# Order of quantization in the expert phase, and order, data types and tables of the routing, in a six-part transformer kernel

## What was changed

In the expert phase one line: the piece is quantized first in VectorE's slot and not last. In the routing: moments, roots and shifts are taken for four tiles at once and not for two; norm is one tile a step; the turn of a tile is put a step ahead of the router's product of the tile before; the counting products use bf16 one-hots, ones and triangle; the lead of the second routing over the attention's projection grows from 3 steps to 5; the scatter is issued tile by tile. The zeros go ahead of each expert's region, in one early transfer, and the last tile of an expert ends at its last row, so that it overlaps the tile before it. No transfers write padding at the end. The tables that follow from this are computed by fewer and wider instructions. The diff, cut:

```diff
@@ expert_phase, VectorE
-            pipeline(dve, SLOTS, [(0, take_bias), (2, finish), (3, norm)] + ([(0, quantize_weights)] if fp4 else []),
+            pipeline(dve, SLOTS, ([(0, quantize_weights)] if fp4 else []) + [(0, take_bias), (2, finish), (3, norm)],
                      loop=False)
@@ route_phase
-    J = 3 if after_attention else 0
+    J = 5 if after_attention else 0
+    STEPS = 2 * EXPERTS
-        onehot = two("onehot", [P, G, EXPERTS])
+        onehot = two("onehot", [P, G, EXPERTS], BF16)
@@ SyncE
-            sp.dma_start(st.sorted_x[EXPERTS * REGION:, :].rearrange("(j p) d -> p j d", p=P),
-                         st.zeros[:].unsqueeze(1).broadcast_to([P, EXPERTS - 1, D])).then_inc(loaded, 16)
+            sp.dma_start(st.sorted_x.rearrange("(e r) d -> r e d", r=REGION)[0:P, :, :],
+                         st.zeros[:].unsqueeze(1).broadcast_to([P, EXPERTS, D])).then_inc(loaded, 16)
@@ VectorE
             def measure(t, p):
...
+                dve.memset(c.pause, 0.0)
+                for j in range(G):
+                    ins = dve.bn_stats(stats[i][:, j, :], st.X[:, t + j, :])
+                c.link(ins)
+                dve.memset(c.pause, 0.0)
+                for j in range(G):
+                    ins = dve.bn_aggr(moments[i][:, j, :], stats[i][:, j, :])
+                c.link(ins)
+                c.done(dve.tensor_scalar(moments[i][:, :, 1], moments[i][:, :, 1], LN_EPS, None, ALU.add))
...
-                     [(J, measure, 2), (J + 2, take_shift, 2), (J + 8, choose, 4), (J + 10, put, 4)], unroll=4, loop=False)
+                     [(J + 12, put, 4), (J, measure, 4), (J + 2, take_shift, 4), (J + 10, choose, 4)], unroll=4, loop=False)
-            q = Chain(dve, tabled, 25).at(0)
+            q = Chain(dve, tabled, TABLED).at(0)
...
+            q.link(dve.tensor_tensor(slot_after[:], each(st.slot_f[:], SLOTS), over(slot_at[:], SLOTS), ALU.is_ge))
+            q.done(dve.tensor_reduce(whichf[:], slot_after[:, EXPERTS:STEPS - 1, :].rearrange("p e s -> p s e"), AX.X, ALU.add))
+            q.link(dve.tensor_tensor(slot_jump[:], slot_after[:], over(slot_step[:], SLOTS), ALU.mult))
+            q.link(dve.tensor_reduce(rowf[:], slot_jump[:].rearrange("p e s -> p s e"), AX.X, ALU.add))
...
@@ ScalarE
-                     [(J + 3, evacuate), (J + 2, norm, 2)], unroll=4, loop=False)
+                     [(J + 5, evacuate), (J + 4, norm)], unroll=4, loop=False)
@@ GpSimd
-            pipeline(pool, TILES, [(J, root, 2), (J + 10, scatter, 4)], unroll=4, loop=False)
-
-            pool.wait_ge(padded, 2)
-            for e in range(EXPERTS):
-                pool.indirect_dma_start(st.sorted_x[:, :], bass.IndirectOffsetOnAxis(ap=pad_slot[:, e:e + 1], axis=0),
-                                        st.zeros[:], None).then_inc(scattered, 16)
-            pool.wait_ge(scattered, 16 * (TILES + EXPERTS))
+            pipeline(pool, TILES, [(J, root, 4), (J + 12, scatter)], unroll=4, loop=False)
+            pool.wait_ge(scattered, 16 * TILES)
@@ TensorE
-                mm = pe.matmul(psN[:, 0:GE], st.upper[:], oh[:].rearrange("p j e -> p (j e)"), start=True, stop=False,
+                mm = pe.matmul(psN[:, 0:GE], st.upper_bf[:], oh[:].rearrange("p j e -> p (j e)"), start=True, stop=False,
...
-                     [(J + 9, count_up, 4), (J + 4, router), (J + 3, turn)], unroll=4, loop=False)
-
-            pe.wait_ge(placed, PLACED * NG)
-            pe.matmul(psN[:, GE:GE + EXPERTS], st.ones[:], before[NG % 2][:], start=True, stop=True).then_inc(counted, 1)
+                     [(J + 5, turn), (J + 11, count_up, 4), (J + 6, router)], unroll=4, loop=False)
+
+            if after_attention:
+                pe.wait_ge(joined, TILES)
+            pe.matmul(psA[0][:, 0:EXPERTS], st.ones[:], before[NG % 2][:], start=True, stop=True).then_inc(counted, 1)
```

More of the change, by code:

```diff
@@ L41 @@
 SROWS = HD * len(QROWS)
-REGION = TOKENS + P
+REGION = P + TOKENS
 def pipeline(eng, n, stages, unroll=2, loop=True):
@@ L158, in _ @@
             pool.memset(st.ones[:], 1.0).then_inc(made, 1)
-            pool.memset(st.upper[:], 1.0).then_inc(made, 1)
+            pool.memset(st.ones_bf[:], 1.0).then_inc(made, 1)
+            pool.memset(st.upper_bf[:], 1.0).then_inc(made, 1)
             pool.memset(st.hide_k_after_q[:], 0.0).then_inc(made, 1)
@@ L163, in _ @@
             pool.iota(st.slot_i[:], pattern=[[1, SLOTS]], base=0, channel_multiplier=0).then_inc(made, 1)
+            pool.iota(st.start_i[:], pattern=[[P, TILES]], base=0, channel_multiplier=0).then_inc(made, 1)
+            pool.iota(st.row_i[:], pattern=[[P, SLOTS]], base=P, channel_multiplier=0).then_inc(made, 1)
             pool.iota(st.late_i[:], pattern=[[0, 4], [-1, EXPERTS]], base=EXPERTS, channel_multiplier=0).then_inc(made, 1)
-            pool.iota(st.region_i[:], pattern=[[0, 4], [REGION, EXPERTS]], base=-1, channel_multiplier=0).then_inc(made, 1)
-            pool.iota(st.pad_i[:], pattern=[[REGION, EXPERTS]], base=0, channel_multiplier=1).then_inc(made, 1)
-            pool.wait_ge(made, 11)
+            pool.iota(st.region_i[:], pattern=[[0, 4], [REGION, EXPERTS]], base=P - 1, channel_multiplier=0).then_inc(made, 1)
+            pool.iota(st.last_i[:], pattern=[[REGION, EXPERTS]], base=0, channel_multiplier=0).then_inc(made, 1)
+            pool.iota(st.next_i[:], pattern=[[REGION, EXPERTS]], base=REGION, channel_multiplier=0).then_inc(made, 1)
+            pool.wait_ge(made, 15)
             for m in (st.ident, st.ident_bf):
@@ L170, in _ @@
                                    pattern=[[-1, P]], channel_multiplier=1).then_inc(made, 1)
-            pool.affine_select(out=st.upper[:], in_=st.upper[:], compare_op=ALU.is_ge, fill=0.0, base=0,
+            pool.affine_select(out=st.upper_bf[:], in_=st.upper_bf[:], compare_op=ALU.is_ge, fill=0.0, base=0,
                                pattern=[[1, P]], channel_multiplier=-1).then_inc(made, 1)
@@ L176, in _ @@
                                fill=NEG, base=0, pattern=[[-1, P]], channel_multiplier=1).then_inc(made, 1)
-            for to, of in ((st.slot_f, st.slot_i), (st.late_f, st.late_i), (st.region_f, st.region_i), (st.pad_f, st.pad_i)):
+            for to, of in ((st.slot_f, st.slot_i), (st.start_f, st.start_i), (st.row_f, st.row_i), (st.late_f, st.late_i),
+                           (st.region_f, st.region_i), (st.last_f, st.last_i), (st.next_f, st.next_i)):
                 pool.tensor_copy(to[:], of[:]).then_inc(made, 1)
-            pool.wait_ge(made, 19)
+            pool.wait_ge(made, 26)
         @block.vector
@@ L188, in route_phase @@
 def route_phase(nc, st, sem, tag, after_attention):
-    names = ("yturned yevac projected joined moment rooted shifted normed turned evacuated logit choice counted "
-             "ranked placed padded tabled scattered halved").split()
+    names = "yturned yevac projected joined moment rooted shifted normed turned evacuated logit choice counted ranked placed tabled scattered halved".split()
     (yturned, yevac, projected, joined, moment, rooted, shifted, normed, turned, evacuated, logit, choice, counted,
-     ranked, placed, padded, tabled, scattered, halved) = (sem(tag + n) for n in names)
-    MOMENTS, CHOICE, HIT, PLACED = 3, 7, 2, 4
+     ranked, placed, tabled, scattered, halved) = (sem(tag + n) for n in names)
+    MOMENTS, CHOICE, HIT, PLACED, TABLED = 3, 7, 2, 4, 21
     G = 4
@@ L206, in route_phase @@
         two = lambda n, s, d=F32: [sb(f"{n}{i}", s, d) for i in (0, 1)]
-        stats, moments = two("stats", [P, 2, 6]), two("moments", [P, 2, 2])
-        rstd, shift = two("rstd", [P, 2]), two("shift", [P, 2])
+        stats, moments = two("stats", [P, G, 6]), two("moments", [P, G, 2])
+        rstd, shift = two("rstd", [P, G]), two("shift", [P, G])
         xnT, yT = two("xnT", [P, KD, P]), two("yT", [P, KD, P])
@@ L215, in route_phase @@
         place = sb("place", [P, TILES])
-        beyond = sb("beyond", [P, EXPERTS - 1, TILES])
-        pad_place, pad_slot = sb("pad_place", [P, EXPERTS]), sb("pad_slot", [P, EXPERTS], U32)
-        tile_start = sb("tile_start", [P, TILES])
         filled = sb("filled", [P, EXPERTS, TILES])
-        tiles_of, skip = sb("tiles_of", [P, EXPERTS]), sb("skip", [P, EXPERTS])
-        first = sb("first", [P, EXPERTS + 1])
-        whichf, jump, rowf = sb("whichf", [P, SLOTS]), sb("jump", [P, EXPERTS, SLOTS]), sb("rowf", [P, SLOTS])
+        tiles_of, first = sb("tiles_of", [P, EXPERTS]), sb("first", [P, EXPERTS])
+        slot_at, slot_step = sb("slot_at", [P, STEPS]), sb("slot_step", [P, STEPS])
+        place_at, place_step = sb("place_at", [P, STEPS]), sb("place_step", [P, STEPS])
+        slot_after, slot_jump = sb("slot_after", [P, STEPS, SLOTS]), sb("slot_jump", [P, STEPS, SLOTS])
+        place_after = sb("place_after", [P, STEPS, TILES])
+        whichf, rowf, resultf = sb("whichf", [P, SLOTS]), sb("rowf", [P, SLOTS]), sb("resultf", [P, TILES])
         XN = st.V
@@ L253, in _ @@
         def _(dve):
```

(109 more changed lines are left out.)

## The computation

```python
x = x + 0.5 * experts(layernorm(x))      # route to 1 of 4 experts, gelu, down projection, layer norm
x = x + attention(layernorm(x))          # causal, 16 heads
x = x + 0.5 * experts(layernorm(x))      # the same weights again
x = x + 0.5 * fp4_ffn(layernorm(x))      # gate, up and down weights in blockwise FP4
x = x + linear_attention(layernorm(x))
x = x + 0.5 * fp4_ffn(layernorm(x))

def experts(x):
    expert_idx = argmax(x @ W_router)                    # first of equal ones
    h = gelu(x @ W1[expert_idx] + b1[expert_idx])
    return layer_norm(h @ Wo + bo + x) * gamma + beta
def fp4_quant_dequant(w):                                # blocks of 16
    scale = max(max(abs(block)) / 6, 1e-12)
    return nearest_of_grid(block / scale) * scale
```

## The kernel as it stood

| | before |
|---|---|
| median of three runs | 2456.76 us (2456.46 to 2456.95) |
| the profiled execution's own time | 2456.01 us |
| its span | 2454.3 us |
| TensorE matmul busy | 2098.6 us, 86% |
| VectorE busy | 1456.1 us, 59% |
| ScalarE busy | 1022.0 us, 42% |
| GpSimd busy | 934.0 us, 38% |
| mean granted TensorE clock, share of full speed | 0.935 |

### One profiled run, no edit

One profiled execution on the slowest core, in us unless ns is written; L12 is line 12 of the kernel. 1 busy time (PEld: TensorE's weight loads), 2 busy tenths in 40 slices (PEclk: granted clock), 3 DMA queues, 4 the chain that ended last, 5 costly groups with the idle time before them and its releaser, 6 DMA issues. The chain is left out here.

```text
span 2454.3 us, 42217 instructions
## 1 busy us (share of the span) xinstructions
PE 2098.6 (86%) x13729; PEld 1456.6 (59%) x13729; DVE 1456.1 (59%) x4048; ACT 1022.0 (42%) x2367; POOL 934.0 (38%) x1160
## 2 busy tenths in 40 slices
PE   7599994969999999894566798599997999879996
PEld 6499992524444444474555697366665666556674
DVE  4222235678888888253333322799966766488883
ACT  3233332416666666541111232233334666533431
POOL 5322227511111121151111133666645666455552
PEclk9999997969999999986787899799998999989998
DMA  4355553454433331113222354200000000000002
GB/s 153 111 194 194 194 170 96 155 99 56 59 53 53 53 53 27 37 61 124 95 93 93 106 202 136 62 13 17 4 1 1 2 2 2 2 1 0 0 1 69
DMA packets 101903, 174.51 MB, mean 71 GB/s; under 512 B 14768, under 2 KB 66256, under 8 KB 101712
## 3 DMA queue, kind: packets, MB, share of 16 engines
q1 hardware_dynamic: 95184, 154.27, 23.5%
q0 software_dynamic: 6528, 17.83, 2.3%
HBM read 136.01 MB, written 35.78 MB: 70 GB/s over the span
## 5 line engine op out<-in xcount | busy, mean ns | idle before, releaser
L1083 DVE TENSOR_REDUCE a_part_max<-a_psS 128x1 f32<-128x512 f32 (+3 forms) x608 | 362.4, 654 | 76.6 <-PE a_psS L1011 68.1
L1139 ACT ACTIVATE a_PT<-a_psE 128x512 f32<-128x512 f32 (+1 forms) x608 | 309.1, 584 | 189.2 <-PE a_psE L1025 172.3
L570 PE MATMUL e_psH<-e_xsT,e_w 128*128 128x128 f32 x2240 | 291.5, 294 | 0.0
L570 PEld LDWEIGHTS e_psH<-e_xsT,e_w 128*128 128x128 f32 x2240 | 287.6, 211 | 0.1
L621 DVE TENSOR_TENSOR e_y<-e_psY,e_xr 128x256 f32<-128x256 f32 x70 | 29.7, 425 | 409.6 <-PE e_psY L579 405.4
L1005 PE MATMUL a_psS<-a_sk,a_sq 96*128 96x512 bf16 (+3 forms) x768 | 234.0, 341 | 23.7 <-DMA a_sk<-qk_parts 19.8
L579 PE MATMUL e_psY<-wo_moe,e_gT 128*128 128x256 f32 x1120 | 253.0, 379 | 0.0
L644 POOL TENSOR_TENSOR e_rstd<-e_moments,minus_half 128x1 f32<-128x1 f32 x70 | 45.1, 645 | 543.3 <-DVE e_moments L122 543.3
L986 POOL TENSOR_SCALAR_AFFINE_SELECT a_PT<-a_PT 128x512 f32<-128x512 f32 x128 | 81.2, 635 | 419.3 <-ACT a_PT L1139 419.3
L601 ACT ACTIVATE e_gT<-e_psH,e_bias 128x128 f32<-128x128 f32 x560 | 159.4, 368 | 163.5 <-PE e_psH L570 161.9
L1025 PE MATMUL a_psE<-a_sq,a_sk 98*128 98x512 bf16 (+3 forms) x768 | 224.3, 329 | 2.5 <-ACT a_PT L1139 1.4
(11 more groups left out here) (283 smaller groups left out, 3946.2 us busy)
## 6 DMA issues: line engine op xcount, KB each, us to landing
e_w<-w_in SPq DMA_DIRECT2D x70, 1024.0 KB, 5.0
a_sq<-qk_parts SPq DMA_DIRECT2D x96, 128.0 KB, 4.5
a_sk<-qk_parts SPq DMA_DIRECT2D x96, 128.0 KB, 7.5
e_xs<-sorted_x SPq DMA_DIRECT2D x70, 128.0 KB, 2.0
e_xr<-sorted_x SPq DMA_DIRECT2D x70, 128.0 KB, 4.2
sorted_y<-e_yo SPq DMA_DIRECT2D x70, 128.0 KB
X<-x_in SPq DMA_DIRECT2D x8, 512.0 KB, 6.4
qk_parts<-q_hi SPq DMA_DIRECT2D x32, 128.0 KB, 1.7
```

Source lines behind the costliest of these rows:

```text
L570: mm = pe.matmul(psH[p][:, n * P:(n + 1) * P], w1[p][:, k, n * P:(n + 1) * P], xsT[p][:, k, :], start=k == 0, stop=k == KD - 1)
L1083: dve.tensor_reduce(part_max[:, c, h0:h0 + heads, qt], psS[place % RING][:, 0:heads * n].rearrange("p (h k) -> p h k", h=heads), AX.X, ALU ...
L1139: act.activation(PT[kt % 2][:, h0:h0 + heads, q0:q0 + n], psE[e % RING][:, 0:heads * n].rearrange("p (h q) -> p h q", h=heads), ACT.Exp, s ...
```

## Expected

The prediction took TensorE to bound both places changed. It summed 128 us (second expert phase), 12 (first routing with padding) and 8 (second routing with padding) to 148 off 2456.8: 2309 us, range 2294 to 2332.

## Timing with the edit

Change in run time: -6.7%.

The changed kernel took 2291.89 us, median of four runs (2291.06 to 2292.76), against 2456.61 us before: 164.7 us less, a ratio of 0.933 with a 95% interval of 0.9314 to 0.9346. The profiled execution's span is 2290.9 us, and its mean granted clock 0.956.

A forecast was written before the change was run, and what follows sets the result against it.

The forecast's parts named there:

- The main cause: Second expert phase: with the piece quantized first in VectorE's slot, TensorE stops waiting for it; 128 us saved.
- about 1 us per group of four tiles, 8 us, in the first routing: First routing: turning a tile ahead and bf16 counting products together save about 1 us per group, 8 us.
- The turn ahead of the router: Routing: turning a tile ahead hides the router's wait for a PSUM copy; part of about 1 us a group.
- The counts: Routing: bf16 halves the counting products, 1.42 us for six in f32; part of about 1 us a group.
- The second routing: Second routing: 4 us from turn and counts, as projections fill TensorE and the pipeline starts later, plus 4 us padding.
- The padding: End of each routing: four padding transfers, 1.26 us apart, go; 4 us each, as VectorE's tables end soon after.
- The way to end slower: Pieces still arrive late, TensorE's wait stays whole, deeper routing pipelines and wider tables cost 8 us: 2465 us; chance 0.02.

## Review

### Why the prediction was right in kind and too small

The prediction was 2309 us, 2294 to 2332; the kernel took 2291.89 us, 164.7 us less than before and 2 us under the range.

**The main cause is the one forecast.** 133.3 of the 164.7 us come from the second expert phase (412.5 to 279.2 us), and the one line that puts the piece first in VectorE's slot takes 132.2 us off the kernel before when it is changed alone. Two engines waited for each other in turn: VectorE's finish (add the residual, measure) waited for the down projection, the last work of TensorE's slot; a piece of the FP4 weights was quantized behind finish; TensorE's next slot began with the turn of that piece and waited 6.16 us. With the piece ahead of finish, whether first or second in the slot, VectorE quantizes it in the time, 9.7 us a slot, in which it used to wait. With the piece ahead of norm but still behind finish the kernel took 2411.86 us, and TensorE still waited 5.31 us for each piece.

**That term was mis-sized low, 128 us for 133.** Counting 925 matmuls at the pace of the first expert phase gave a saving of 135 us, and 7 us were then taken off because VectorE has little slack and each slot also copies its piece. That deduction was too large: VectorE still idles 0.7 to 1.9 us before nearly every finish, a slot with a piece takes 7.5 us, and the whole phase took 279.2 us against 277.3 for the first expert phase, which has no pieces.

**The gain holds more than the waits.** TensorE's idleness in the phase fell by 98.3 us. Its busy time for the same 1786 matmuls fell by 35.0 us, with the granted clock up from 0.85 to 0.97: in the kernel before, the up projection behind a wait took 6.06 us in one slot and 4.68 in the next; in the changed kernel it takes 3.74. Of the two levels, 1.2 and 2.4 GHz, the clock stood at the lower for a part of each such slot, after an idle gap of 6 us. The Trainium skill's page "TensorE: Matmul & The Clock Gate", section "HAM oscillation — how this bites in real kernels", describes this for gaps that are waits for a transfer, bursts of matmuls that begin slowly after each gap; the trace agrees by these numbers, with waits for VectorE. Pricing by the pace of a whole undisturbed phase took it in; the sum of the waits alone would have missed a quarter.

**The step that failed is "about 1 us per group of four tiles, 8 us, in the first routing".** In the middle of that routing a group fell from 9.34 to 6.83 us, 2.5 us, and the stretch by 23.5 us where 8 and 4 for the padding were forecast. Two terms were too small:

- The turn ahead of the router: norm and copy do alternate with the turn, as forecast, but this cycle takes 1.65 us a tile against 2.01. With the turn put back behind the router alone, a group took 8.05 us, 1.2 longer, and the first routing 9.9 us longer (the kernel 14.3).
- The counts (small products that count each expert's tokens): forecast as a halving of small products that partly hide. In the kernel before, counts between two turns put them 1.3 us further apart, in the changed kernel 0.3. With f32 counts alone put back, a group took 8.25 us, 1.4 longer, the first routing 11.3 us longer, and the kernel 20.1: TensorE works through its matmuls in order, so a count ahead of the next turn delays the cycle by nearly all its length.

The two explain the group: 2.6 us by these two runs, against 2.5 gained. Over the stretch 9.9 and 11.3 are more than the 18.0 us (23.5 less 5.5 for the padding) that is left for both. Half of that difference of 3.2 us is a loss that the prediction's sum left out: with four tiles measured at once the first turn starts at 9.9 us, not 8.3. That the other half is overlap of the two is not shown, since no run put both back. The other parts of the routing's change (four tiles measured at once, norm and scatter tile by tile) were not tried alone either.

**The second routing, 8 us forecast, gave 9.2, and the agreement is in part luck.** Put back one at a time, f32 counts cost 8.2 us here, the turn behind the router 4.4 and four late transfers of zeros 5.2, together twice the gain. Against them stands a later start: the router's first turn comes 20.5 us after the phase's first turn where it was 13.1. The prediction named the deeper lead, but its sum has no term for it; no run changed the lead alone, so what it takes back is not shown.

**The padding, 4 us for each routing, was about right, a little low:** four late transfers of zeros put back cost 5.5 and 5.2 us. The wider tables cost nothing that shows: in the first routing they are done by 74 us, and the expert phase's first row load starts at 79.0 us, moving with the last indirect write.

**The way to end slower, 2465 us, did not occur.** It needed pieces that still come late; with the piece first, none of TensorE's waits for a piece is left in the trace.

### What to carry to other kernels

Where two engines pass work in a fixed order, look in each engine's slot for work with ready inputs that stands behind a wait for the other engine: moving it ahead of that wait was worth 132 us here, while a place that was earlier but still behind the wait gave up 122 us of the gain. Price such a move by the pace of an undisturbed phase of the same work, which holds the clock too, and not by the sum of the waits. In a cycle between engines add up what stands in program order between two of its links; idle time elsewhere in the cycle does not hide it.

### What the runs showed of the hardware that was not expected

How much the type costs in very small products: three bf16 products of 128 x 12 and less took 0.22 us together, and the same in f32, as six instructions, 1.42 us. The median weight load of these products was 104 ns in bf16 and 333 ns in the changed kernel with f32 counts. On GpSimd the root of four columns took 1.03 us where that of two took 0.70, so that one call for four tiles is cheaper than two, but the first tile waits longer.
